# Row panels of an adjacency matrix read from HBM with a pitch of 32 KB in place of 16 KB

**Trace summary.** The page is one execution under the profiler, slowest core; times in us unless marked ns, Lnnn a source line. Parts: engine busy times, 40 slices in busy tenths (PEclk is TensorE's granted clock), DMA queues, the critical chain, the costliest instruction groups (busy, mean ns, idle before and its releaser), DMA issues.

```text
span 846.4 us, 3158 instructions; the slowest of 8 cores (836.1 to 846.4 us)
## 1 busy us (share of the span) xinstructions
PE 363.0 (43%) x612; PEld 156.2 (18%) x612; DVE 273.3 (32%) x200; ACT 256.2 (30%) x302; POOL 191.1 (23%) x137
## 2 busy tenths in 40 slices
PE   0205353544334343525243444334352524369875
PEld 0102121211111111112111211111110201134354
DVE  0033232333333333323233333333332323343345
ACT  0033232323333333323232333333332323253344
POOL 0992212121212121121212121212121121230001
PEclk9857658565867775667668565857667675669988
DMA  8999999999999999999999999999999999999992
GB/s 276 337 336 342 335 339 340 338 342 332 344 339 341 341 340 334 338 335 339 340 342 332 340 337 344 335 334 341 339 337 341 327 334 341 331 340 340 339 297 80
DMA packets 25940, 278.48 MB, mean 329 GB/s; under 512 B 2880, under 2 KB 3008, under 8 KB 11328
## 3 DMA queue, kind: packets, MB, share of 16 engines
q1 hardware_dynamic: 25488, 277.49, 97.2%
q10 hardware_dynamic: 432, 0.79, 0.3%
HBM read 277.22 MB, written 1.05 MB: 329 GB/s over the span
## 4 chain that ended last, share of the span: by engine, by line
DMA 87%; DVE 8%; SPq 3%; issue 1%; PE 1%; ACT 0%; POOL 0%; DVEq 0%; ACTq 0%; POOLq 0%
DMA row_ring<-rows 87%; DVE sums L330 8%; SPq L195 2%; SPq L208 1%; PE ps L436 1%; SPq L200 0%; POOL rstd L271 0%; DVEq L329 0%; ACT res L316 0%; POOL dis L239 0%; ACT tail_y L295 0%; ACT row_ring L285 0%; DVE res L383 0%; SPq L207 0%; DVE stats L352 0%
## 5 line engine op out<-in xcount | busy, mean ns | idle before, releaser
L393 PE MATMUL ps<-col_ring 128*128 128x512 f32 x424 | 305.4, 887 | 445.6 <-ACT col_ring L295 445.6
L330 DVE TENSOR_REDUCE sums<-row_ring 128x1 f32<-128x2048 f32 (+2 forms) x115 | 256.4, 2230 | 527.6 <-DMA row_ring<-rows 527.6
L285 ACT ACTIVATE row_ring<-row_ring 128x2048 f32<-128x2048 f32 (+2 forms) x115 | 214.6, 1866 | 530.5 <-DMA row_ring<-rows 530.3
L235 POOL TENSOR_TENSOR col_sum<-col_sum,col_ring 128x1024 f32<-128x1024 f32 x56 | 131.1, 2340 | 537.5 <-DMA col_ring<-far_colx 536.3
L393 PEld LDWEIGHTS ps<-col_ring 128*128 128x128 f32 x424 | 119.1, 295 | 630.9 <-issue 630.9
L239 POOL TENSOR_TENSOR dis<-deg,minus_half 128x1 f32<-128x1 f32 x56 | 30.7, 549 | 85.0 <-DVE deg L336 85.0
L393 PE MATMUL ps<-own 128*128 128x512 f32 x64 | 27.6, 592 | 0.0
L295 ACT ACTIVATE col_ring<-col_ring,dis 128x256 f32<-128x256 f32 x53 | 26.1, 493 | 4.0 <-POOL dis L239 4.0
L285 ACT ACTIVATION_READ_ACCUMULATOR row_ring<-row_ring 128x1 f32 x115 | 21.4, 186 | 0.0
L403 PE MATMUL ps<-wt_sb,xt_sb 128*128 128x256 f32 x12 | 5.4, 644 | 25.7 <-DMA xt_sb<-tail_xt 25.7
L285 ACT ACT_TABLE_LOAD x1 | 1.3, 1283 | 46.3 <-DMA row_ring<-rows 46.3
(11 more groups left out here) (29 smaller groups left out, 40.2 us busy)
## 6 DMA issues: line engine op xcount, KB each, us to landing
row_ring<-rows SPq DMA_DIRECT2D x111, 2048.0 KB, 26.4
col_ring<-far_colx SPq DMA_DIRECT2D x53, 640.0 KB, 27.9
own<-own_colx SPq DMA_DIRECT2D x2, 2560.0 KB, 16.3
col_ring<-far_colx SPq DMA_DIRECT2D x3, 512.0 KB, 27.1
row_ring<-rows SPq DMA_DIRECT2D x1, 1024.0 KB, 16.6
out<-res SPq DMA_DIRECT2D x4, 256.0 KB, 2.1
row_ring<-rows SPq DMA_DIRECT2D x1, 512.0 KB, 12.6
row_ring<-rows SPq DMA_DIRECT2D x2, 256.0 KB, 5.4
```

The costliest lines, as they stand in the source:

```text
L235: pool.tensor_tensor(col_sum[:, :], col_sum[:, :], col(j), ALU.add).then_inc(col_sum_done, 1)
L285: act.activation(part, part, ACT.Copy, accum_out=sums[:, j, 1 + 2 * c:2 + 2 * c])\
L330: dve.tensor_reduce(sums[:, j, 2 + 2 * c:3 + 2 * c], row_ring[:, n % SLOTS, width // 2:width], AX_X, ALU.add).then_inc(dve_summed, 1)
L393: ins = pe.matmul(h_ps(h, i), x[:, h * P:(h + 1) * P], columns[:, i * BANK:(i + 1) * BANK], start=first, stop=last)
```

**Timings so far.**

- time, median of 3: 842.99 us (842.71 to 844.31)
- span of the profiled execution, slowest core (core 1): 846.4 us
- its own lowest span among the cores (core 3): 836.1 us
- TensorE busy: 363.0 us (43%)
- VectorE busy: 273.3 us (32%)
- ScalarE busy: 256.2 us (30%)
- GpSimd busy: 191.1 us (23%)
- DMA packets: 25940, 278.48 MB, mean 329 GB/s

**Reference program.**

```python
deg = adj.sum(axis=1)
dis = (deg + 1e-08) ** (-0.5)
a_norm = dis[:, None] * adj * dis[None, :]
h = a_norm @ x
out = layernorm(x + h @ W.T + b)      # over the last axis, eps 1e-5
```

**Modification.** The input `rows` is laid out in HBM as whole rows of 8192 floats, in place of two separate blocks of half rows for each panel. A chunk is then the left or the right half of 128 rows. The arrangement on the host follows. Nothing else differs.

```diff
-    rows = nc.dram_tensor("rows", [FAR, CHUNKS, P, CHUNK], F32, kind="ExternalInput").ap()
+    rows = nc.dram_tensor("rows", [FAR, P, N], F32, kind="ExternalInput").ap()
...
-                    sp.dma_start(row_ring[:, n % SLOTS, 0:columns.stop - columns.start], rows[j, half, :, columns])\
+                    sp.dma_start(row_ring[:, n % SLOTS, 0:columns.stop - columns.start], rows[j, :, half * CHUNK + columns.start:half * CHUNK + columns.stop])\
                         .then_inc(rows_in[n % SLOTS], 16)
...
-        far_rows = np.delete(adj.reshape(CORES, OWN, P, CHUNKS, CHUNK), core, axis=0).reshape(FAR, P, CHUNKS, CHUNK)
+        far_rows = np.delete(adj.reshape(CORES, OWN, P, N), core, axis=0).reshape(FAR, P, N)
...
-            "rows": np.ascontiguousarray(far_rows.transpose(0, 2, 1, 3)),
+            "rows": np.ascontiguousarray(far_rows),
```

**Effect.** Faster: a run takes 1.0% less time than it did.

With the pitch of 32 KB the kernel takes 835.05 us (median of 4 runs, 834.14 to 835.63); the kernel before, with the run beside it added, 843.17 us (842.71 to 844.31). The ratio is 0.9896, 95% interval 0.9878 to 0.9914: faster by 1.0%, or 8.1 us.

A forecast was written before the change was run, and what follows sets the result against it. The prediction took the kernel to be bound by its loads, with the DMA engines busy for a share of 1.00. With the row loads' rate unchanged the sum was 843.0 + 0 = 843 us; it predicted 843.5 us, range 836 to 854.

The forecast's parts named there:

- bound by its loads: Whole kernel: DMA engines of the slowest core busy for a share of 1.00; 87% of the last-ending chain is row loads.
- the stretch behind the last row load: End of the kernel: the last 14 us, behind the last row load, were to stay the same.
- The engines seem to sit near a limit of their own: Busy stretch: rate hardly varies, 337 against 341 GB/s on two cores; what HBM takes away shows as about 1% between cores.
- the sum: Whole kernel: 843.0 + 0 = 843 us if the row loads, 84% of the work, keep their rate.
- The way to a gain: Row loads: fewer collisions between cores sharing a memory bring the slowest to core 3, 836 us; faster by over 0.2%: 0.23.
- The way to a loss: Row loads: fewer banks or channels of HBM, 1.5% slower, adds 10 us: 853 us; slower by over 0.2%: 0.35.

**Why the prediction was wrong.**

The prediction forecast 843.5 us, in the range of 836 to 854, with a chance of 0.42 for no change (within 0.2%), 0.35 for slower and only 0.23 for faster. The kernel took 835.05 us.

The main cause of the measured outcome: when two or more cores stream at once, row loads whose 16 KB pieces lie one right behind the other in HBM, as one block of 2 MB, are served more slowly and less evenly than loads whose pieces lie 32 KB apart. In the kernel before, the last of the 16 DMA engines had fallen 7.8 us behind the mean of the engines near the end of the stream, and with 32 KB 3.4 us; the mean engine gained another 3.7 us. Together that is 8.1 us, in one profiled execution of each kernel as a mean of the cores; the median times differ by 8.1 us as well. With one core alone both pitches take the same time, 672.8 and 673.0 us; with two cores the 16 KB pitch takes 839.0 us and the 32 KB pitch 832.0 us, a ratio of 0.992. A layout with pitch 32 KB whose gaps hold another panel gained as much (ratio to the kernel before 0.989) as the change itself (0.990), so it is not that whole rows are read. Whether it is the distance between the pieces, or the other places of the memory that each engine then reads, is not told apart: a layout that kept the pitch of 16 KB but let each load begin 128 KB further on, with spare rows between, had about half of the gain (0.994).

- That the kernel is bound by its loads, that packets and bytes stay the same, that nothing on the compute engines counts, and that the stretch behind the last row load stays: right. The profile after shows 25940 packets and 278.48 MB again, 87% of the chain on DMA, and 12.5 us behind the last row load where it was 12.6.
- "The engines seem to sit near a limit of their own": this step failed. It was read from rates of 337 and 341 GB/s on two cores with a DMA share of 1.00, and what HBM takes away was put at the 1% between them. The DMA engines of a core moved 426 GB/s when it ran alone. The limit was something that the cores share: a second core took each from 426 to 342 GB/s. In that state the pattern of addresses counts, and the runs alone don't tell whether it is the memory itself or the way to it. The Trainium skill, "HBM Reference", section "Specifications (TRN2)", says that the two cores of a pair share one memory of about 716 GB/s, some 358 GB/s each, and that one alone measures about 425. The runs agree for one alone, at 426 GB/s; with two at once each moved about 342 GB/s, some 4% below the 358.
- This is the step by which the time came out wrong: the sum was 843.0 us plus 0, as the row loads, 84% of the bytes read, were to keep their rate. That term was 0 and measured -8.1 us. Only the mean rate was looked at; that a load ends with the last of 16 engines, and that the engines drift apart, was not in the sum. It is more than half of the difference (4.4 us), and the sag to 297 GB/s near the end of the stream of the kernel before was there to be seen.
- The way to a gain, fewer collisions between cores that share a memory, lay where the runs point (the layout matters only when cores stream at once), though no run shows collisions as such. It was sized wrongly: it let the slowest core do what core 3 did, "1% less, 836 us". Core 3 lost time as well; after the change it ended at 834.1 us and the fastest core at 830.7. The best core of a run in which all cores stream is no floor. The number was also not the sum that it stands beside: 836 us is the span of core 3, while 1% less than 843.0 us is 834.6 us. With its own 1% the range would have held 835.05 us, by luck: the reasoning would have been no better.
- The way to a loss, 32 KB falling on fewer banks, for 853 us, did not come about at 32 KB. With a pitch of 64 KB the kernel was still faster than before (ratio 0.992), though the mean engine was slower than with 32 KB (738.5 against 735.7 us). The Trainium skill, "DMA: Bandwidth & Descriptors", section "Latency and other measured facts", tells of copies between HBM tensors whose rate is low at pitches of 512 KB and more, down to 103 GB/s at 4 MB, with aliasing of memory channels as its inferred reason. No run here has such a pitch, so nothing here shows it. That the layout can matter at the same bytes and pieces is shown here, at 16 against 32 KB.

What stays open: why 16 KB is served worse, by which part of the path, and how much of it is the pitch and how much the place of an engine's rows; how addresses are spread over the memory was not seen, nor which engine falls behind. Whether the two cores must be neighbours isn't shown. No run changed the lag alone. That it costs time rests on the bookkeeping and on two comparisons at nearly equal mean rates. In the execution of the kernel before, six cores whose mean engines needed 731.9 to 733.0 us ended at 836.1 to 836.6 us with a lag of 4.5 to 7.5 us, and at 838.3 to 843.4 us with 8.2 to 10.8 us. On two cores, with mean engines at 729.7 and 729.9 us, the execution with 5.0 us of lag in place of 9.3 ended 4.1 us sooner (833.6 against 837.7 us).

**What to carry to other kernels.**

Where several cores stream at once and the loads are the limit, the layout in HBM is worth a trial even if bytes, packets and piece sizes stay the same: here it gave 1%, and cores that end closer together. To tell a limit of a core's own DMA engines from one that the cores share, run one core alone; the busy share doesn't tell, it was 1.00 at 342 GB/s and 1.01 at 426. Look at the last of the 16 engines of a load, not only at the mean rate: here the marks of a large lag were cores that ended up to 10.3 us apart with the same program, and a rate that sagged before the end of the stream.

**What the runs showed that was not expected.**

- One core alone runs the whole kernel in 672.8 us, 20% under eight cores; two cores (839.0 us) already cost what eight do (840.05 us on that chip).
- Chips differ by more than the change is worth: the kernel before took 837.3, 840.1, 843.2 and 851.4 us in four sets of runs, while the ratio of a 32 KB pitch to the kernel before was 0.990 and 0.989 on two of them with eight cores, and 0.990 on a third with two cores against the eight of before.
- The DMA engines of one core drift apart over hundreds of us while other cores stream: the last is 2.6 us behind the mean at the 6th row load and 7.8 us at the 105th, as a mean of the cores, and 10.8 us on the worst. On a core alone it is 2.3 us behind at the same place.
